# Softmax reciprocals as a logarithm and two exponentials on another engine

### What is the reference?

```python
def reference(x, Wq, Wk, Wv, Wo, w_gate, w_up, w_down):
    xn = layernorm(x)
    q = split_heads(xn @ Wq) + pos
    k = split_heads(xn @ Wk) + pos
    v = split_heads(xn @ Wv)
    scores = einsum('bhqd,bhkd->bhqk', q, k) * 1024 ** -0.5
    attn = softmax(where(causal_mask, m_inf, scores))
    s = einsum('bhqk,bhkd->bhqd', attn, v).merge_heads() @ Wo
    g = silu((silu(xn @ wg.T) * (xn @ wu.T)) @ wd.T)   # weights are int32 / 127
    return x + s * g
```

### What does the change do?

The sums of a block stay in `den`. ScalarE takes the logarithm in place, behind the second exponential of one batch, and writes exp(-ln) to each half of `rs` behind those of the next two batches. VectorE loses its two reciprocals; it multiplies the block four batches after its sums were made, instead of two. The output fills of the last pair start two batches later. Behind the last step ScalarE does all three in a row.

```diff
--- before.py
+++ after.py
@@ -133,6 +133,7 @@
 
 
 SUMS = [[] for _ in range(NBATCH + 2)]
+SUMMED_IN = {}
 SUM_GROUP, _groups = {}, 0
 for _k in range(NSTEP):
     if is_first(_k):
@@ -142,6 +143,7 @@
             SUM_GROUP.update({_s: _groups for _s in _group})
             SUMS[_group[-1] // 2 + 2].append(_group)
             _groups += 1
+        SUMMED_IN[_group[-1] // 2 + 2] = block_of(_k)
 
 
 def parts(unit):
@@ -259,7 +261,7 @@
 STRIPS = True
 END_B = PB * (NP - 1)
 spread_out([("o", q, e) for q in range(3) for e in range(EC)][:3 * EC - 3],
-           range(END_B + 7, NBATCH), [END_B + 7, END_B + 13, END_B + 24])
+           range(END_B + 9, NBATCH), [END_B + 9, END_B + 15, END_B + 26])
 LATE = [(("o", 2, _e), 0, EC) for _e in range(EC - 3, EC)]
 END = [(("o", 3, _e), 0, EC) for _e in range(EC)]
 
@@ -427,7 +429,8 @@
         sc_done, exp_done, masked, av_done = (sem("sc_done"), sem("exp_done"), sem("masked"),
                                               sem("av_done"))
         sm_done, sm_copied, sm_read = sem("sm_done"), sem("sm_copied"), sem("sm_read")
-        av_read, rs_done, ao_done = sem("av_read"), sem("rs_done"), sem("ao_done")
+        av_read, ln_done, rs_done, ao_done = (sem("av_read"), sem("ln_done"), sem("rs_done"),
+                                              sem("ao_done"))
         g_landed, xt_landed = sems("g_landed", 8), sems("xt_landed", 8)
         gated, out_ready, out_stored = sem("gated"), sem("out_ready"), sems("out_stored", 8)
 
@@ -742,6 +745,17 @@
                         scalar.wait_ge(g_done, v - 1)
                     scalar.activation(tg[v % 2][:], down_of(v), AF.Tanh, scale=CG).then_inc(tanh2_done, 1)
 
+                def log_sum(blk):
+                    scalar.wait_ge(sm_read, blk + 1)
+                    scalar.activation(den[blk % 2][0:64, :], den[blk % 2][0:64, :], AF.Ln).then_inc(ln_done, 1)
+
+                def reciprocal(blk, half):
+                    scalar.wait_ge(ln_done, blk + 1)
+                    if half == 0 and blk >= 1:
+                        scalar.wait_ge(ao_done, blk)
+                    scalar.activation(rs[64 * half:64 * half + 64, :], den[blk % 2][0:64, :], AF.Exp,
+                                      scale=-1.0).then_inc(rs_done, 1)
+
                 for k in range(NSTEP):
                     p, j, i, _ = STEP[k]
                     if i == 0 and j == 0:
@@ -751,6 +765,17 @@
                         scalar.wait_ge(sm_done, SUM_GROUP[k - 8] + 1)
                     scalar.activation(ex[k % 8][:], sc[k % 2][:], AF.Exp, scale=SM,
                                       bias=bias[:, NJ * p + j:NJ * p + j + 1]).then_inc(exp_done, 1)
+                    if k % 2 == 1:
+                        b = k // 2
+                        if b - 1 in SUMMED_IN:
+                            log_sum(SUMMED_IN[b - 1])
+                        if b - 2 in SUMMED_IN:
+                            reciprocal(SUMMED_IN[b - 2], 0)
+                        if b - 3 in SUMMED_IN:
+                            reciprocal(SUMMED_IN[b - 3], 1)
+                log_sum(NP * NJ - 1)
+                reciprocal(NP * NJ - 1, 0)
+                reciprocal(NP * NJ - 1, 1)
 
             @block.vector
             def _(vector):
@@ -911,14 +936,6 @@
                     vector.wait_ge(sm_copied, blk + 1)
                     vector.tensor_tensor(d, sm[0:64, :], d, ALU.add).then_inc(sm_read, 1)
 
-                def reciprocals(blk):
-                    d = den[blk % 2][0:64, :]
-                    vector.wait_ge(sm_read, blk + 1)
-                    if blk >= 1:
-                        vector.wait_ge(ao_done, blk)
-                    vector.reciprocal(rs[0:64, :], d).then_inc(rs_done, 1)
-                    vector.reciprocal(rs[64:128, :], d).then_inc(rs_done, 1)
-
                 def block_scaled(blk):
                     p, j = blk // NJ, blk % NJ
                     vector.wait_ge(rs_done, 2 * (blk + 1))
@@ -929,7 +946,6 @@
                 vector.wait_ge(consts_landed, 48)
                 for unit, lo, hi in FIRST:
                     fill(unit)
-                summed, inverted = [], []
                 for b in range(NBATCH):
                     for k in (2 * b - 2, 2 * b - 1):
                         if k >= 0:
@@ -941,20 +957,15 @@
                             fill(unit)
                     if b >= 1 and is_last(2 * b - 1):
                         values_out(2 * b - 1)
-                    for blk in inverted:
-                        block_scaled(blk)
-                    for blk in summed:
-                        reciprocals(blk)
-                    summed, inverted = [], summed
+                    if b - 4 in SUMMED_IN:
+                        block_scaled(SUMMED_IN[b - 4])
                     for ks in SUMS[b]:
                         if is_last(ks[-1]):
                             sums_out(ks[-1])
-                            summed.append(block_of(ks[-1]))
                 for k in (NSTEP - 2, NSTEP - 1):
                     mask(k)
                 values_out(NSTEP - 1)
                 sums_out(NSTEP - 1)
-                reciprocals(NP * NJ - 1)
                 block_scaled(NP * NJ - 1)
                 for unit, lo, hi in LATE + END:
                     fill(unit)
```

### What does the profiler show before the change?

The page is one execution under the profiler, slowest core; times in us unless marked ns, Lnnn a source line. Parts: engine busy times, 40 slices in busy tenths (PEclk is TensorE's granted clock), DMA queues, the critical chain, the costliest instruction groups (busy, mean ns, idle before and its releaser), DMA issues.

```text
span 1479.1 us, 37124 instructions; the slowest of 8 cores (1464.9 to 1479.1 us)
## 1 busy us (share of the span) xinstructions
PE 1298.5 (88%) x14677; PEld 608.4 (41%) x14677; DVE 801.5 (54%) x1275; ACT 684.3 (46%) x705; POOL 36.7 (2%) x62
## 2 busy tenths in 40 slices
PE   3899999999999999899798787897897896977796
PEld 1444444444444446444344343343344342322232
DVE  5735546544211126655765665755756656566557
ACT  1322122121111100577577576676676675885550
POOL 1000000000000000000000000000000000000000
PEclk9999999999999999999899799898998998997998
DMA  9334143251333320000001000000000000045866
GB/s 252 93 58 100 29 101 93 37 86 22 67 90 93 93 64 15 16 3 17 2 2 31 2 2 17 2 2 17 2 2 16 2 17 2 2 76 145 159 181 184
DMA packets 31302, 81.17 MB, mean 55 GB/s; under 512 B 3744, under 2 KB 3872, under 8 KB 31008
## 3 DMA queue, kind: packets, MB, share of 16 engines
q1 hardware_dynamic: 23184, 50.37, 12.0%
q0 software_dynamic: 7520, 28.31, 11.5%
q10 hardware_dynamic: 432, 0.10, 0.0%
HBM read 90.31 MB, written 16.78 MB: 72 GB/s over the span
## 4 chain that ended last, share of the span: by engine, by line
PE 71%; DVE 16%; issue 8%; ACT 3%; DMA 1%; DVEq 0%; ACTq 0%; POOL 0%; SPq 0%; POOLq 0%
PE sc L552 15%; PE pf L599 9%; PE sc L576 8%; PE sc L643 7%; DVE rs L920 7%; PE av L663 6%; PE pf L607 6%; DVE rs L919 4%; PE av L552 4%; PE sm L552 4%; PE pf L629 4%; PE av L576 4%; PE sm L682 3%; ACT ex L752 2%; DVE kk L837 1%
## 5 line engine op out<-in xcount | busy, mean ns | idle before, releaser
L752 ACT ACTIVATE ex<-sc,bias 128x1024 bf16<-128x1024 f32 x544 | 575.1, 1111 | 320.1 <-PE sc L643 318.9
L663 PE MATMUL av<-ex,vv 128*32 128x512 bf16 (+3 forms) x2560 | 183.7, 368 | 65.4 <-DVE ex L893 61.5
L552 PE MATMUL sc<-xn,wgu 128*128 128x512 bf16 x1024 | 228.8, 381 | 6.8 <-ACT xn L715 4.0
L599 PE MATMUL pf<-xn,wqk_s 128*32 128x512 bf16 (+1 forms) x2736 | 207.7, 406 | 17.9 <-DVE kk L837 17.6
L643 PE MATMUL sc<-qq,kk 64*128 64x512 bf16 (+3 forms) x1280 | 194.6, 364 | 13.6 <-ACT ex L752 10.1
L552 PEld LDWEIGHTS sc<-xn,wgu 128*128 128x128 bf16 x1024 | 99.8, 98 | 126.2 <-issue 9.8
L607 PE MATMUL pf<-wv,xn 128*32 128x256 bf16 (+1 forms) x3200 | 129.2, 283 | 24.7 <-DVE vv L852 24.3
L643 PEld LDWEIGHTS sc<-qq,kk 64*128 64x128 bf16 x1280 | 56.3, 95 | 160.0 <-issue 153.6
L663 PEld LDWEIGHTS av<-ex,vv 128*32 128x32 bf16 x2560 | 68.9, 100 | 128.2 <-issue 92.8
L682 PE MATMUL sm<-ex,ones_s 128*32 128x512 bf16 (+3 forms) x1280 | 117.2, 369 | 0.1
L576 PE MATMUL sc<-h,wd 128*128 128x512 bf16 x528 | 115.8, 379 | 0.0
(11 more groups left out here) (86 smaller groups left out, 968.8 us busy)
## 6 DMA issues: line engine op xcount, KB each, us to landing
wgu<-wgu POOLq DMA_DIRECT2D x24, 512.0 KB, 5.2
xo<-x_own SPq DMA_DIRECT2D x16, 512.0 KB, 16.2
xr<-x_oth SPq DMA_DIRECT2D x16, 512.0 KB, 5.3
g_spill<-ag SPq DMA_DIRECT2D x32, 256.0 KB, 2.4
gs<-g_spill SPq DMA_DIRECT2D x32, 256.0 KB, 7.1
xs<-x_t SPq DMA_DIRECT2D x32, 256.0 KB, 8.1
out_t<-os SPq DMA_DIRECT2D x32, 256.0 KB, 4.9
wd<-wd POOLq DMA_DIRECT2D x8, 768.0 KB, 7.8
```

What stands on the lines that cost most here:

```text
L552: mm = tensor.matmul(dst, wgu[hc % 4][:, first + ec * 128:first + (ec + 1) * 128], xn_group(q)[:, ec, :], start=(ec == 0), stop=(ec == EC ...
L599: mm = tensor.matmul(dst[lane, :], wqk[:, at0 + lane.start:at0 + lane.stop], xn_group(g)[:, ec, :], start=(ec == 0), stop=(ec == EC - 1))
L663: mm = tensor.matmul(av[32 * t:32 * t + 32, q0:q0 + w], vv[p // 2 % 2][:, slot, p % 2 * 128 + 32 * t:p % 2 * 128 + 32 * t + 32], ex[k % 8] ...
L752: scalar.activation(ex[k % 8][:], sc[k % 2][:], AF.Exp, scale=SM, bias=bias[:, NJ * p + j:NJ * p + j + 1]).then_inc(exp_done, 1)
```

### What were the times without the change?

| | |
|---|---|
| Time, median of 3 | 1480.29 us (lowest 1479.92) |
| Profiled execution | 1480.67 us, span of its slowest core 1479.1 us |
| PE busy | 1298.5 us (88%) |
| DVE busy | 801.5 us (54%), of it 107.1 + 106.8 us in the 64 reciprocals (64x512, 3346 and 3338 ns each) |
| ACT busy | 684.3 us (46%), of it 575.1 us in the 544 exponentials (128x1024, 1111 ns each), idle before them 320.1 us |
| Granted TensorE clock, 600 to 1340 us | 0.92 |

### Faster or slower?

Change in run time: -9.1%.

The changed kernel took 1349.39 us (median; lowest 1339.11) against 1480.47 us beside it: a ratio of 0.9093, with a 95% interval of 0.9028 to 0.9157. The prediction of 1362 us lies 1% above it and the range holds it. In some executions of either kernel, called disturbed here, the cores of one die show a lower granted clock and the time is longer; medians can contain such executions, ratios leave them out.

The account below looks back on a forecast made before the run. The prediction took TensorE as the limit in attention, working in program order and often held by VectorE. Its sum was 1480 - 100 - 30 + 10 + 2 = 1362 us, with 1325 to 1435 us eight times in ten.

Parts of the forecast that it names:

- What held TensorE: Attention stage: masks and fill copies queue behind VectorE's 3.34 us reciprocals, two in one batch of every block, and TensorE waits.
- The waits: TensorE's four largest waits for VectorE, 116.3 us in all: about 100 us expected to go.
- The clock: TensorE's matmuls behind some 25 long waits run at lower clock, 1.3 us each: about 30 of 33 us to go.
- ScalarE's new work: 96 added activations of 64x512 on ScalarE, 57 us, mostly in its idle time: 10 us put on the path.
- The later output fills: Moving the output fills two batches later costs perhaps 2 us.
- The rival, alternating tables: Logarithm and exponential on ScalarE need different tables, two loads per block, 82 us: ending near 1435 us, chance 0.25.
- The strongest way to the other side: Table loads with all new ScalarE work on the path and half-clock waits: 141 us over 32 blocks, about 1503 us.

### Why was the prediction right?

**What held TensorE.** The prediction said that masks and fill copies queue behind VectorE's reciprocals, and that TensorE waits for those. It is so, and it is the main cause of the 131 us: with two reciprocals put back on VectorE whose results nobody reads, 6.7 us in each block, the kernel took 1.0047 times the time of the one before, and TensorE's waits for masks were 61.1 us again, against 61.5 before and 10.2 in the changed kernel.

**The waits, put at 100 us.** TensorE's four largest waits for VectorE (for masks, for copies of the V and K projections, for output tiles) went from 116.3 to 12.4 us, so 104 us; what is left is masks and output tiles, as forecast. The scores wait 14.2 us more for the exponentials (10.1 to 24.3 us), which the prediction counted under ScalarE's work. Other small waits and the front make up the rest of the 94.0 us by which TensorE's idle time fell.

**The clock, put at 30 us.** The prediction took it that a long wait is followed by matmuls at a lower clock, with the same eight matmuls at 0.60 us ahead of one and 1.09 us behind it, and counted some 25 such waits at 1.3 us. The trace bears the step out: behind a wait of 3.46 us twelve matmuls took 1.47 instead of 0.83 us, at a granted clock of 0.52. TensorE's busy time fell by 36.9 us for the same matmuls. The mean granted clock of the attention stage rose from 0.92 to 1.00, and it fell back to 0.91 when the dead reciprocals brought the waits back, so it follows from the waits. This term was 7 us small.

**ScalarE's new work, put at 10 us.** The prediction let most of the 57 us of activations fall into ScalarE's idle time. Most did: with no logarithm and no exponential of the sums the kernel took 0.8961 of the time of before and with them 0.9093, a difference of 19.5 us, about a third of their 60 us. By the intervals it is 8 to 31 us, so the forecast of 10 isn't refuted, though it looks small. An activation takes 0.62 us and the usual gaps are 0.26 to 0.48 us, so a part of each sticks out; at the block looked at, three of them made three batches 0.3 to 0.5 us longer. The last logarithm and exponentials stand in the open for 2.3 us.

**The later output fills, put at 2 us.** No run isolates that shift, so this term stays open. The kernel with the two dead reciprocals has the shift and ScalarE's new work as well, and took 0.5% more than the one before.

**How the sum met the time.** TensorE's span fell by 130.9 us where the sum had 118. Of the difference, 7 us is the clock and 4 us the waits, against 4 us that the scores' wait came out above the 10; the rest, some 6 us, is small waits, the front, and the 2 us put for the output fills, for which the trace has no row. No two large errors cancel, but the figures of 25 long waits and of 10 us for ScalarE had no rows behind them, and that they came so near is partly luck.

**The rival, alternating tables.** If logarithm and exponential had needed different tables, each block would have paid two loads, some 82 us. The trace has one extra load of 1283 ns in all. The prediction put this rival near 1435 us; its own sum gives 1362 + 82 = 1444 us, outside its range. The chance of 0.25 was spent on something that the profile before couldn't tell, since it has no logarithm. The strongest way to the other side was built on it and fell with it.

**What the gain needs.** Three variants bound it. With one reciprocal on VectorE and a copy of 0.42 us for the other half, the kernel took 0.9292 of the time of before, 78% of the gain for 43% less absence. With both reciprocals on VectorE, but in two different batches, it took 0.9519, 53% of the gain for no less work. With the three activations on ScalarE in one batch instead of three, it took 0.9364, so dealing them out is worth 30% of the gain. So it matters how long an engine in program order serves nobody at one time, against the slack around it. But the longest piece doesn't decide alone: two pieces of 3.34 us in batches that follow each other cost more than one of 3.9 us, and 26.6 us of their waits came from sums that had to stand behind the second piece.

### What carries over to other kernels?

When an engine that is only half busy ends many waits of the bottleneck, look in its list for the long instruction ahead of the short ones that others wait for: here 6.7 us of reciprocals in front of masks of 0.3 us. Move it to the engine with idle time in the same stretch, and cut it into pieces near the size of that engine's idle gaps, one in each turn; here three pieces of 0.6 us, one in each gap of up to 0.5 us, cost 0.3 to 0.5 us together, and 1.9 us in one gap cost 1.4. Before moving anything, ask whether half of it is redundant: computing once and copying gave 78% of this gain with two lines.

### What was not expected of the hardware?

- A reciprocal of 64x512 f32 on VectorE takes 3.34 us, and a copy of that tile to the other partitions 0.42 us, an eighth. The same tile's logarithm or exponential takes 0.62 us on ScalarE, so all three together, 1.9 us, are shorter than one reciprocal.
- Waits in short pieces cost little clock here. With the three activations in one batch, 57.7 us of waits for the exponentials in pieces of at most 2.2 us left the stage at a mean granted clock of 0.99. In the variant with one reciprocal and a copy, TensorE's largest wait was 36.1 us in pieces of up to 4.3 us and the stage's clock 0.98, and in the kernel before, with pieces of up to 7.4 us, it was 0.92. The first of the three waits more in all than the second (78.8 against 67.7 us from 598 us on), at a clock no lower.
- The last microseconds of an absence cost more than they last. In each block the second reciprocal takes VectorE away for 2.9 us more than a copy does, and it cost 3.3 us; the stage's clock was 0.92 with it and 0.98 without it.
